# A four-layer graph block on eight cores: inputs laid out by partition, the mask spread by TensorE, and two load queues

**Profile.** The page is one execution under the profiler, slowest core; times in us unless marked ns, Lnnn a source line. Parts: engine busy times, 40 slices in busy tenths (PEclk is TensorE's granted clock), DMA queues, the critical chain, the costliest instruction groups (busy, mean ns, idle before and its releaser), DMA issues.

```text
span 116.0 us, 1470 instructions; the slowest of 8 cores (108.3 to 116.0 us)
## 1 busy us (share of the span) xinstructions
PE 87.1 (75%) x486; PEld 71.7 (62%) x486; DVE 76.9 (66%) x223; ACT 49.0 (42%) x108; POOL 54.3 (47%) x70
## 2 busy tenths in 40 slices
PE   4913740898884798677879959799999999999200
PEld 4802430785363278274649949698999999899100
DVE  5170029206669899989854999947591099788991
ACT  4010120115427295839499941549930331513400
POOL 2000296370769999496999966730800002002221
PEclk9995555559999999999999999999999999999975
DMA  3587799998100000000000000000000000100103
GB/s 86 137 141 153 133 251 324 336 355 294 37 3 6 0 0 0 0 6 0 0 0 0 6 0 0 0 0 0 6 0 0 0 0 3 45 6 0 45 0 90
DMA packets 6382, 7.14 MB, mean 62 GB/s; under 512 B 483, under 2 KB 5731, under 8 KB 6246
## 3 DMA queue, kind: packets, MB, share of 16 engines
q1 hardware_dynamic: 6374, 7.04, 22.3%
HBM read 6.51 MB, written 0.52 MB: 61 GB/s over the span
## 4 chain that ended last, share of the span: by engine, by line
DVE 32%; PE 30%; DMA 11%; issue 9%; SPq 7%; POOL 6%; ACT 2%; POOLq 1%; DVEq 0%
DMA adj<-in_adj 11%; PE bank L1203 9%; PE bank L1246 8%; DVE shift L733 3%; DVE bn L720 3%; SPq L249 3%; POOL rstd L370 3%; PE bank L1047 3%; DVE stats L724 2%; DVE var_eps L727 2%; PE bank L1033 2%; PE bank L1151 2%; PE bank L1179 2%; DVE room L802 1%; DVE room L785 1%
## 5 line engine op out<-in xcount | busy, mean ns | idle before, releaser
L1203 PE MATMUL bank<-conv_h,w_hi 128*128 128x256 f32 x52 | 15.1, 290 | 1.4 <-DVE conv_l L818 1.4
L376 POOL TENSOR_TENSOR rstd<-var_eps,minus_half 128x2 f32<-128x2 f32 (+1 forms) x5 | 3.2, 640 | 26.1 <-DVE var_eps L928 26.1
L1203 PE MATMUL bank<-conv_l,w_hi 128*128 128x256 f32 x52 | 14.7, 283 | 0.0
L1203 PE MATMUL bank<-conv_h,w_lo 128*128 128x256 f32 x52 | 14.7, 283 | 0.0
L1047 PE MATMUL bank<-adjt,x_in 128*128 128x256 f32 x16 | 7.6, 643 | 9.2 <-DMA x_in<-in_x 4.8
L370 POOL TENSOR_TENSOR rstd<-var_eps,minus_half 128x2 f32<-128x2 f32 x12 | 8.8, 734 | 11.5 <-DVE var_eps L727 11.3
L333 POOL TENSOR_TENSOR w_lo<-w_raw,w_hi 128x384 fp32r<-128x384 f32 (+1 forms) x13 | 12.2, 960 | 1.2 <-ACT w_hi L583 1.2
L1047 PEld LDWEIGHTS bank<-adjt,x_in 128*128 128x128 f32 x16 | 4.9, 327 | 11.1 <-DMA x_in<-in_x 5.3
L1203 PEld LDWEIGHTS bank<-conv_h,w_hi 128*128 128x128 f32 x52 | 9.8, 189 | 1.7 <-DVE conv_l L818 1.6
L1203 PEld LDWEIGHTS bank<-conv_h,w_lo 128*128 128x128 f32 x52 | 9.8, 189 | 0.0
L1203 PEld LDWEIGHTS bank<-conv_l,w_hi 128*128 128x128 f32 x52 | 9.8, 189 | 0.0
(11 more groups left out here) (147 smaller groups left out, 255.5 us busy)
## 6 DMA issues: line engine op xcount, KB each, us to landing
w_raw<-in_w_split SPq DMA_DIRECT2D x1, 1280.0 KB, 13.5
adjt<-in_adj_t SPq DMA_DIRECT2D x4, 256.0 KB, 8.3
adj<-in_adj SPq DMA_DIRECT2D x2, 512.0 KB, 12.2
adjt_kept<-in_adj_t SPq DMA_DIRECT2D x2, 512.0 KB, 12.7
w_raw<-in_w_split SPq DMA_DIRECT2D x1, 576.0 KB, 11.9
x_in<-in_x SPq DMA_DIRECT2D x2, 256.0 KB, 7.7
mask_in<-in_mask SPq DMA_DIRECT2D x2, 256.0 KB, 8.1
out_x<-room SPq DMA_DIRECT2D x3, 128.0 KB, 1.8
```

The costliest lines, as they stand in the source:

```text
L1203: op = pe.matmul(out.rearrange("p (g n) -> p g n", g=2), block_of(wp, w), part[which][:, :, k:k + half], start=(at == 0 and n == 0), stop= ...
```

**Starting point.**

| | before |
|---|---|
| time, median of 3 runs | 115.79 us (115.15 to 116.81) |
| profiled execution, slowest core (core 3) | span 116.0 us |
| spans of the eight cores | 108.3 to 116.0 us |
| PE busy | 87.1 us (75%) |
| DVE busy | 76.9 us (66%) |
| ACT busy | 49.0 us (42%) |
| POOL busy | 54.3 us (47%) |
| load queue, q1 | 6374 packets, 7.04 MB |
| DMA packets under 2 KB | 5731 of 6382 |
| HBM read / written | 6.51 MB / 0.52 MB |
| GB/s, first ten slices of 2.9 us | 86 137 141 153 133 251 324 336 355 294 |

**Reference program.**

```python
# layer 0
out = adj @ (x @ W) + bias;  out = where(out >= 0, out, prelu_a * out)
# layer 1
h = (1 + eps) * x + adj @ x;  out = relu(h @ W1 + b1) @ W2 + b2
# layer 2
sim = (x @ W) @ x.T * adj
out = softmax(where(nodemask[None, :], sim, -1e30)) @ x
# layer 3
xc = relu(bn2(conv17(relu(bn1(conv1(x))))) + x)
s = x @ w_se.T + b_se;  A = exp(-dist2(s, s)) * adj
x_in = concat(xc, A @ relu(x @ w_msg.T + b_msg))
out = GRU gates of (x_in @ w_ih.T + b_ih, x @ w_hh.T + b_hh), state x
# after each layer
x = layernorm(x + out)
```

**Modification.** The host lays out x, adj, adj transposed and the output so that each partition's values of a pair lie together in HBM. The vectors of parameters are loaded with the first weights. ScalarE's queue loads x, the first weights, the biases and the mask; SyncE's queue loads the rest. The mask comes as one row on one partition; VectorE turns it into 0/1, and TensorE spreads it (times 1e14 for adj, times -1e16 for the scores) by a product with a one-row matrix. GpSimd adds this to adj in one pass, and no longer multiplies. Layer 1's (1 + eps) diagonal goes into blocks of its own (`adj_self`), so that `adjt` stays whole for layer 3 and is not loaded again; layer 1's node product is made of twice as many matmuls of 128 columns. GpSimd's list is in another order.

```diff
-    x_d = x.rearrange("(k g) (t p) c -> k p (g t) c", g=2, p=P)
-    adj_d = adj.rearrange("(k g) (t p) m -> k p (g t) m", g=2, p=P)
-    adj_t_d = adj_t.rearrange("(k g) (t p) n -> k p (g t) n", g=2, p=P)
-    mask_d = mask.rearrange("(k o g) n -> k o (g n)", g=2, o=1)
-    out_d = out.rearrange("(k g) (t p) c -> k p (g t) c", g=2, p=P)
+    x_d = x.rearrange("k p (b c) -> k p b c", c=P)
+    adj_d = adj.rearrange("k p (b m) -> k p b m", m=nodes)
+    adj_t_d = adj_t.rearrange("k p (b n) -> k p b n", n=nodes)
+    mask_d = mask.rearrange("(o g) n -> o (g n)", o=1)
+    out_d = out.rearrange("k p (b c) -> k p b c", c=P)
...
+        w_vec = sb("w_vec", [P, VEC_ROOM + FULL_BLOCKS * P])
+        vec, w_all = w_vec[:, 0:VEC_ROOM], w_vec[:, VEC_ROOM:VEC_ROOM + FULL_BLOCKS * P]
+        mask_in = sb("mask_in", [1, graphs * nodes], I32)
+        mask_rows = sb("mask_rows", [P, graphs * nodes], BF16)
...
-                self.adjt_kept = own("adjt_kept", [P, blocks, nodes])
+                self.adj_self = own("adj_self", [P, blocks, P])
                 self.adj = own("adj", [P, blocks, nodes])
-                self.mask_in = own("mask_in", [P, cols], I32)
-                self.masked = own("masked", [P, 2, nodes])
-                self.unmasked = own("unmasked", [P, 2, nodes])
-                self.mask_neg = own("mask_neg", [P, 2, nodes], BF16)
+                self.far = own("far", [P, 2, nodes])
+                self.spare = own("spare", [P, 2, nodes])
...
-            def load_mask(p):
-                sp.dma_start(p.mask_in[:, :], mask_d[p.k].broadcast_to([P, cols])).then_inc(sem(f"mask_in_{p.k}"), 16)
-
             def load_adj(p):
                 sp.dma_start(p.adj[:, :, :], adj_d[p.k]).then_inc(sem(f"adj_in_{p.k}"), 16)

-            def load_adjt_kept(p):
-                sp.dma_start(p.adjt_kept[:, :, :], adj_t_d[p.k]).then_inc(sem(f"adjt_kept_{p.k}"), 16)
-
-            def load_bias():
-
-                sp.wait_ge(sem("zero_bias"), 1)
-                sp.dma_start(bias_raw[0:FEATS:GROUPS[1], :, :], bias_rows.rearrange("(o r) c -> o r c", o=1)
-                             .broadcast_to([len(GROUPS), len(BIAS_ROWS), P])).then_inc(sem("bias_in"), 16)
-
-            def load_vec():
-                sp.dma_start(vec[:, :], vecs).then_inc(sem("vec_in"), 16)
-
-            def load_w_full(part, lo, hi):
-                sp.dma_start(w_all[:, lo * P:hi * P], w_full[:, lo * P:hi * P]).then_inc(sem(f"w_full_in{part}"), 16)
+            def load_w_full():
+                lo, hi = VEC_ROOM + P, VEC_ROOM + FULL_BLOCKS * P
+                sp.dma_start(w_vec[:, lo:hi], w_full[:, lo:hi]).then_inc(sem("w_full_in1"), 16)
...
             load_adjt(a, 0)
-            load_x(a)
-            load_bias()
-            load_mask(a)
             load_adjt(a, 1)
             load_adjt(b, 0)
-            load_vec()
-            load_w_full(0, 0, 1)
-            load_mask(b)
             load_adjt(b, 1)
-            load_x(b)
-            load_w_full(1, 1, FULL_BLOCKS)
+            load_w_full()
             load_adj(a)
+            load_adj(b)
             load_w_split(0, 0, HH)
-            load_adj(b)
             load_w_split(1, HH, split_in)
-            load_adjt_kept(a)
-            load_adjt_kept(b)
...
+                pool.memset(mask_rows[:, :], 0.0).then_inc(sem("zero_mask"), 1)
...
-            def masks(p):
-
-                pool.wait_ge(sem(f"mask_in_{p.k}"), 16)
-                pool.tensor_scalar(p.masked[:, :, :], p.mask_in[:, :].rearrange("p (g n) -> p g n", g=2),
-                                   0.0, None, ALU.is_equal).then_inc(sem("masked"), 1)
-                pool.wait_ge(sem("masked"), p.n)
-                pool.tensor_scalar(p.unmasked[:, :, :], p.masked[:, :, :], -1.0, 1.0, ALU.mult, ALU.add)\
-                    .then_inc(sem("unmasked"), 1)
-
             def adjacency(p, g):

                 if g == 0:
-                    pool.wait_ge(sem("unmasked"), p.n)
+                    pool.wait_ge(sem("far"), p.n)
                     pool.wait_ge(sem(f"adj_in_{p.k}"), 16)
                 at = p.adj[:, graph_tiles(g), :]
-                pool.tensor_tensor(at, at, p.unmasked[:, g:g + 1, :].broadcast_to([P, tiles, nodes]), ALU.mult)\
-                    .then_inc(sem("adj_keep"), 1)
-                pool.wait_ge(sem("adj_keep"), 2 * p.k + g + 1)
-                pool.tensor_tensor(at, at, p.masked[:, g:g + 1, :].broadcast_to([P, tiles, nodes]), ALU.add)\
+                pool.tensor_tensor(at, at, p.far[:, g:g + 1, :].broadcast_to([P, tiles, nodes]), ALU.add)\
                     .then_inc(sem("adj_m"), 1)

             def diagonal(p):

-                pool.wait_ge(sem("self_diag"), 1)
-                pool.wait_ge(sem("u0_ps"), 2 * p.n)
+                if p.k == 0:
+                    pool.wait_ge(sem("self_diag"), 1)
+                for g in range(2):
+                    pool.wait_ge(sem(f"adjt_in{g}_{p.k}"), 16)
                 by_graph = p.adjt[:, :, :].rearrange("p (g t) n -> p g t n", g=2)
+                self_by_graph = p.adj_self[:, :, :].rearrange("p (g t) n -> p g t n", g=2)
                 for t in range(tiles):
-                    at = by_graph[:, :, t, t * P:(t + 1) * P]
-                    op = pool.tensor_tensor(at, at, self_diag[:, :].unsqueeze(1).broadcast_to([P, 2, P]), ALU.add)
+                    op = pool.tensor_tensor(self_by_graph[:, :, t, :], by_graph[:, :, t, t * P:(t + 1) * P],
+                                            self_diag[:, :].unsqueeze(1).broadcast_to([P, 2, P]), ALU.add)
                 op.then_inc(sem("diag"), 1)
...
             constants()
+            zero_edges(a)
             layer_parameters()
-            zero_edges(a)
             diagonal(a)
-            masks(a)
             rsqrt(0, a, 0)
             rsqrt(0, a, 1)
+            diagonal(b)
+            rsqrt(0, b, 0)
+            rsqrt(0, b, 1)
             adjacency(a, 0)
-            rsqrt(0, b, 0)
-            diagonal(b)
-            rsqrt(0, b, 1)
-            sum_taps(0, 4)
-            sum_taps(4, 8)
-            low_weights(0)
             rsqrt(1, a, 0)
             rsqrt(1, a, 1)
             adjacency(a, 1)
-            masks(b)
+            sum_taps(0, 4)
+            sum_taps(4, 8)
             adjacency(b, 0)
+            low_weights(0)
             low_weights(1)
             rsqrt(1, b, 0)
...
+            def load_x(p):
+                act.dma_start(p.x_in[:, :, :], x_d[p.k]).then_inc(sem(f"x_in_{p.k}"), 16)
+
+            def load_w_full():
+                act.dma_start(w_vec[:, 0:VEC_ROOM + P], w_full[:, 0:VEC_ROOM + P]).then_inc(sem("w_full_in0"), 16)
+
+            def load_bias():
+
+                act.wait_ge(sem("zero_bias"), 1)
+                act.dma_start(bias_raw[0:FEATS:GROUPS[1], :, :], bias_rows.rearrange("(o r) c -> o r c", o=1)
+                              .broadcast_to([len(GROUPS), len(BIAS_ROWS), P])).then_inc(sem("bias_in"), 16)
+
+            def load_mask():
+                act.dma_start(mask_in[:, :], mask_d).then_inc(sem("mask_in"), 16)
...
-            def mask_scores(p):
-
-                act.wait_ge(sem("masked"), p.n)
-                act.activation(p.mask_neg[:, :, :], p.masked[:, :, :], ACT.Copy, scale=MASKED).then_inc(sem("mask_neg"), 1)
+            def copy_far(p):
+
+                act.wait_ge(sem("far_ps"), p.n)
+                act.activation(p.far[:, :, :], p.bank[:, 3, :].rearrange("p (g n) -> p g n", g=2), ACT.Copy)\
+                    .then_inc(sem("far"), 1)
...
+            load_x(a)
+            load_w_full()
+            load_bias()
+            load_x(b)
+            load_mask()
             copy_u0(a, 0)
             copy_u0(a, 1)
             positive_part(a)
             copy_u0(b, 0)
             copy_u0(b, 1)
+            copy_far(a)
+            copy_far(b)
...
-                dve.memset(first_row[:, :], 0.0).then_inc(sem("zero_rows"), 1)
+                dve.memset(far_row[:, :], 0.0)
+                dve.memset(far_score_row[:, :], 0.0).then_inc(sem("zero_rows"), 1)
                 dve.wait_ge(sem("zero_rows"), 1)
                 for row in GROUPS:
                     dve.memset(part_rows[row:row + 1, :], 1.0)
-                dve.memset(first_row[0:1, :], 1.0).then_inc(sem("rows"), 1)
+                dve.memset(far_row[0:1, :], FAR)
+                dve.memset(far_score_row[0:1, :], FAR_SCORE).then_inc(sem("rows"), 1)
+
+            def masked_keys():
+
+                dve.wait_ge(sem("mask_in"), 16)
+                dve.wait_ge(sem("zero_mask"), 1)
+                dve.tensor_scalar(mask_rows[0:1, :], mask_in[:, :], 0.0, None, ALU.is_equal).then_inc(sem("masked"), 1)
...
-                if g == 0:
-                    dve.wait_ge(sem(f"adjt_kept_{p.k}"), 16)
                 dve.wait_ge(sem("near"), 2 * p.k + g + 1)
                 at = graph_tiles(g)
-                dve.tensor_tensor(p.near[:, at, :], p.near[:, at, :], p.adjt_kept[:, at, :], ALU.mult)\
```

(96 more changed lines are left out.)

**Estimate beforehand.** It took the arrival of inputs before pair b's first layer as the bound. Core 3: 116.0 - 9.6 + 1.5 = 107.9; core 0: 108.3 - 3.0 + 1.3 = 106.6; forecast 107.0 us, range 103.5 to 110.5.

**After the run.** The edit saved 3.2% of the run time.

The changed kernel takes 112.0 us (median of 4 runs, 111.66 to 112.35) beside 116.22 us before: a ratio of 0.968, 95% interval 0.963 to 0.972. It is faster, but by 4.2 us and not by the 9 that were forecast, and 112.0 lies above the range.

What follows compares the result with a forecast made beforehand.

Steps and rivals of the forecast that it cites:

- What bounds the kernel, and that the rest slides: Before pair b's first layer: input arrival bounds the kernel; the 7.69 us between cores' starts there is the 7.7 between ends.
- The start at 11 us: Pair b's first layer on TensorE: starts at about 11 us on a badly served core, gaining some 9.6 us on core 3.
- The base of the sum: Ends of the cores before the change, from which gains were subtracted: 116.0 us on core 3, 108.3 on core 0.
- The added costs: On TensorE: two mask products of 0.4 to 0.6 us each, perhaps 0.5 us for layer 1's narrower products; 1.5 on core 3.
- VectorE's wait for the mask: Before pair a's first residual: if both queues hold each other up, pair b starts at 22 us, some 119 us; slower, 0.02.

**Why the prediction was wrong.**

The forecast was 107.0 us, with a range of 103.5 to 110.5, from the idea that the loads of x and adj transposed bound the first layer and that pair b's first product would start at about 11 us on a badly served core. The time was 112.0 us. The main cause is a load that the forecast left out: TensorE waited 4.02 us on the slowest core for the bias rows, and pair b's first product started at 14.89 us.

**What bounds the kernel, and that the rest slides: right.** The distance from pair b's first product to the end was 95.4 us on the slowest core before and 95.6 after. What made the kernel faster is that the slowest cores no longer wait for pair b's x: that product started at 20.64 us on the slowest core before and starts at 14.89 now, without a wait for a load right before it. The layout in HBM is the larger part of that by its middle value: put alone into the kernel before it gave a ratio of 0.974 (0.966 to 0.983), the whole change 0.968 (0.963 to 0.972).

**The start at 11 us: wrong, and the main cause of the miss.** The wait for the bias rows was put at nothing. They were hidden before only because the graphs' loads were slower. The change put these 13.5 KB on ScalarE's queue behind x and the first weights, and beside a SyncE queue that by then had issued its adj transposed: 1.1 to 1.4 MB ahead of them and not 0.5. VectorE could take them up at 10.05 us on the slowest core (5.7 on the slowest core before) and split them until 12.67, while TensorE, whose node products of pair a were done at 8.8 us, waited 4.02 us. Even on the best served core, where the start was put at 9.5 to 10 us, it came at 12.41.

This was shown from both sides. With all loads on one queue and the bias rows issued third, the ratio to the kernel before was 0.958. On the same single queue with the rows issued ninth, behind pair b's x, it was 0.967, the changed kernel's; x had landed by 11.2 us there, and TensorE waited 4.74 us for the bias rows alone. The intervals of these two overlap (0.952 to 0.965 and 0.957 to 0.977); the cores tell them apart: pair b's first product started at 10.8 to 12.3 us and six of eight cores ended at 104.7 to 107.4, against 14.1 to 15.4 and all at 109.4 to 110.6. With the two queues kept and the rows issued early, as the second load of SyncE, it was 0.950, 1.8% under the changed kernel, though this also let pair b's x be issued sooner.

When the rows are taken up goes with what was issued ahead of them: 5.5 to 6.8 us with 0.5 MB ahead (one queue, third), 5.9 to 7.7 with 0.9 MB (SyncE's second place), 7.7 to 10.1 with 1.1 to 1.4 MB (the changed kernel), 9.6 to 11.1 with 1.6 MB (one queue, ninth). In the first three their issue starts at 2.1 us, in the last at 4.3. It does not go with the bulk behind: when SyncE's 2.9 MB of adj and split weights were held back until 10.1 to 11.1 us, the rows were as late as ever, 7.9 to 9.9 us, and the ratio was 0.963. The Trainium skill, page "DMA: Bandwidth & Descriptors", section "Issuing engines are not separate DMA queues", says that starting loads on several engines saves only the issue time, which is small; the runs agree, compared like with like: 0.950 and 0.958 for two queues and one with the rows early, with overlapping intervals, 0.968 and 0.967 with the rows late.

**Pair b's x was late as well.** It landed at 11.7 to 13.6 us over the cores, at 13.6 on the slowest, since ScalarE issued it only at 3.4 us, behind its wait for the cleared bias tile. So on that core the start could not have come before 13.6 us with the bias rows in time; it hid behind them. With x brought to 10.1 to 11.1 us and the bias rows left late nothing was gained. With both early, the start was at 10.8 to 12.3 us on one queue and at 10.4 to 13.4 on two, so the 11 us were nearly within reach.

**The base of the sum: mis-sized by 1.8 us.** The sum started from a span of 116.0 us and was given as a time. The time lies 1.7 to 1.9 us above an execution's longest span, before and after. Even with the start at 11 us the time would have been 11 + 95.4 + 1.8 = 108.2, not 107.0. The sum also gave 107.9 us for the slowest core and 106.6 for the fastest, and the forecast was put between the two, though the slowest core's time is what is measured: another 0.9 us. And the page of before happened to show a long span: with 1.8 us more its time would be 117.8 (an estimate), above all four measured ones (115.15 to 116.81), and in seven later executions with a median time of 116.17 us the longest span was 114.0 to 115.2. In a usual execution there was less to gain.

**The added costs: too high.** 1.5 us were set aside for the mask's products and layer 1's narrower ones. The rest after pair b's start grew by 0.2 us on the slowest core; the two mask products took 0.60 us together on it. Part of the difference is the clock: pair b's eight first products took 3.78 us at a granted clock of 0.50 before and take 2.52 us now.

**VectorE's wait for the mask: harmless.** This wait, ahead of pair a's first residual, was named as the way to a slower kernel. On the slowest core VectorE takes up the mask straight after the bias rows and then waits another 2.52 us for ScalarE. On the others it waits at most 1.3 us for the mask, and on every one of them it waits for ScalarE afterwards.

```profile
12.65 0.67 DVE L680 TENSOR_SCALAR mask_rows<-mask_in 1x1024 bf16<-1x1024 int32 x1
15.84 0.75 DVE L745 SCALAR_TENSOR_TENSOR room<-room,one_minus_a,x_in 128x512 f32<-128x512 f32 x1 [2.52 <-ACT room L438]
```

**A second limit that was not seen.** With the bias rows early, the cores start sooner, but the slowest one gains less. On one queue six cores ended at 104.7 to 107.4 us and two at 109.2 and 109.3: on one of those the granted clock stood at 0.50 (1.2 GHz) from 20 to 25 us, the same four products of layer 1 took 3.78 in place of 1.98 us, and the rest took 97.7 in place of 95.2 us; on the other the products and the rest took as long. The longest span was 109.3 to 110.2 us in each execution of that kernel. The kernel's time is that of its unluckiest core, so this holds it at 111.2 us. What brings the fall on one core and not on another stays open: from pair b's first product up to the fall a core with it and one without had done the same products in the same times, 0.3 us apart. Filling TensorE's gaps there wasn't tried.

**What to carry to other kernels.**

When a change makes the large loads faster, list every small thing that the first products also need and read from the trace when each of them is ready, with the operations that follow its landing; the next limit is often a few kilobytes that were hidden until then. A small load that is needed early should be issued early: in these runs it came the later the more had been issued ahead of it, on its own queue or another's. A second queue gave no lasting advantage: it brings a load forward by issuing it sooner (pair b's x by 7.6 us and not 11), and others land later for it. A wait ahead of an issue holds back every load behind it on that queue. Where the metric is the slowest of eight cores, compare spans with spans and times with times, and expect part of a gain on the median core to be missing on the slowest.

**What the runs showed of the hardware.**

- A load of 13.5 KB took 7.93 us from issue to landing on the slowest core of the changed kernel, with 1.1 to 1.4 MB issued ahead; with the 2.9 MB behind it held back it was as late over the cores (usable at 7.9 to 9.9 us, and 7.7 to 10.1 without the hold).
- With all loads on one queue the granted clock fell to 0.50 in layer 1 on two of the eight cores, at a cost of 2.5 us each, and not on a core that ran the same products 0.3 us ahead of one of them.
- VectorE's subtraction of the bias parts took 0.96 us on core 0 of the changed kernel while GpSimd was adding the diagonal (7.87 to 9.39 us), and 0.55 us on core 4, where GpSimd rested:

```profile
8.85 0.96 DVE L704 TENSOR_TENSOR bias_rest<-bias_raw,bias_parts 64x384 f32<-64x384 f32 x1
```

```profile
10.76 0.55 DVE L704 TENSOR_TENSOR bias_rest<-bias_raw,bias_parts 64x384 f32<-64x384 f32 x1
```

```profile
7.87 1.52 POOL L332 TENSOR_TENSOR adj_self<-adjt,self_diag 128x256 f32<-128x256 f32 x2
```

  The whole split took 3.3 us there and 2.3 us on core 0 of the kernel before, 1.0 us more on the path that now sets the start; on the slowest core it took 2.6 us. The Trainium skill, page "SBUF — State Buffer", section "SBUF: two separate sides", says of the port pair that VectorE and GpSimd share that it is "an **exclusive lock**, not a bandwidth split"; the trace agrees so far as VectorE's operation got longer while GpSimd's ran; whether by a lock or by a shared rate, one such pair can't tell.
